# Wide filler products in TensorE's waits, an image awaited in parts, and loops that end at the convolutions

## The diff under test

`keep_clock(n)` issues n products of 128x128 weights with 512 columns into a PSUM bank whose content nobody reads. Four are issued ahead of the fifth chunk of column transforms, four ahead of the row transforms, two ahead of the mixing, two ahead of the inverse columns and one ahead of the inverse rows. The image's nine loads are counted in three parts, and VectorE waits for each part just ahead of its first statistics. The two small group products of the first norm move eight row transforms later. VectorE takes the second of the two copies of the modes from ScalarE. ScalarE's and VectorE's loops now start at the convolutions, as TensorE's does.

```diff
--- before.py
+++ after.py
@@ -110,7 +110,9 @@
 X_FIRST = 7
 ZERO_SPLIT = 8192
 X_LATE = N_XLOAD - X_FIRST
-STAT_FIRST = X_FIRST * XLOAD // ROW2
+X_PARTS = 3
+WARM = 4
+WARM_AT = 4
 ROWS_AT = 8192
 ROW_BUFS = 5
 
@@ -226,8 +228,8 @@
         w_loaded, w_ready = sem("w_loaded"), sem("w_ready")
         wd, wa = sem("wd"), sem("wa")
         xh_loaded = [sem(f"xh_loaded{i}") for i in range(ROW_BUFS)]
-        x_loaded = [sem(f"x_loaded{i}") for i in range(2)]
-        X_LOADS = (X_FIRST, N_XLOAD - X_FIRST)
+        x_loaded = [sem(f"x_loaded{i}") for i in range(X_PARTS)]
+        X_LOADS = N_XLOAD // X_PARTS
         fsum_done = sem("fsum_done")
         zero_first = sem("zero_first")
         u_stored = [sem(f"u_stored{i}") for i in range(2)]
@@ -312,7 +314,7 @@
                 for hh in range(2):
                     sp.dma_start(big[hh * IMG_C:(hh + 1) * IMG_C, i * XLOAD:(i + 1) * XLOAD],
                                  x[bass.ds(b, 1), :, hh * HALF:(hh + 1) * HALF, :]
-                                 .rearrange("b c r w -> (b c) (r w)")[:, i * XLOAD:(i + 1) * XLOAD]).then_inc(x_loaded[i >= X_FIRST], 16)
+                                 .rearrange("b c r w -> (b c) (r w)")[:, i * XLOAD:(i + 1) * XLOAD]).then_inc(x_loaded[i * X_PARTS // N_XLOAD], 16)
 
             def image(b, last):
                 for i in range(ROW_BUFS, N_CHC):
@@ -363,9 +365,16 @@
             pe.wait_ge(w_loaded, 16 * N_WEIGHTS)
             pe.wait_ge(w_ready, 2)
 
+            def keep_clock(n, bank=7):
+
+                for _ in range(n):
+                    pe.matmul(ps[bank][:, :], fe_w[:, :], exp_w[:, 0:8, :], start=True, stop=True)
+
             def transform(b, first):
 
                 for i in range(N_CHC):
+                    if i == WARM_AT:
+                        keep_clock(WARM)
                     of_buf = len(range(i % ROW_BUFS, N_CHC, ROW_BUFS))
                     pe.wait_ge(xh_loaded[i % ROW_BUFS], b * (32 * of_buf) + 32 * (i // ROW_BUFS + 1))
                     for a in range(2):
@@ -393,13 +403,14 @@
                     if ky % 8 == 7:
                         mm.then_inc(a2_ready, 1)
 
-                    if ky == 7:
+                    if ky == 15:
                         pe.wait_ge(mv_done, b + 1)
                         pe.matmul(ps[0][:, 0:1], group_avg[:, :], mv[:, 0:1], start=True, stop=True).then_inc(gm_ready, 1)
-                    if ky == 15:
+                    if ky == 23:
                         pe.wait_ge(gmd_done, b * 2 + 1)
                         pe.matmul(ps[1][:, 0:1], group_avg[:, :], gm[:, 2:3], start=True, stop=True).then_inc(gvar_ready, 1)
 
+                keep_clock(2, 3)
                 pe.wait_ge(dc_done, b + 1)
                 pe.wait_ge(a2_p, b * 4 + 4)
                 pe.wait_ge(a2_q, b * 4 + 4)
@@ -434,6 +446,7 @@
                                        start=True, stop=True, skip_group_check=True)
                     mm.then_inc(zz_ready, 1)
 
+                keep_clock(1)
                 pe.wait_ge(zz_act, b * 16 + 16)
                 pe.wait_ge(zz_dve, b * 16 + 16)
                 for i in range(N_ROW2):
@@ -538,7 +551,7 @@
                 act.wait_ge(gvar_ready, b * 2 + n)
                 act.activation(gm[:, 3:4], ps[1][:, 0:1], ACT.Sqrt, bias=eps[:, :]).then_inc(dev_done, 1)
 
-            def image(b):
+            def transform(b):
                 for i in range(N_CHC):
                     act.wait_ge(a1_ready, b * (2 * N_CHC) + 2 * i + 1)
                     act.activation(y_w[:, 0, :, :, i * CHC:(i + 1) * CHC].rearrange("p y r c -> p c r y"),
@@ -550,7 +563,6 @@
                     act.wait_ge(a2_ready, b * 4 + i + 1)
                     v = ps[4 + i][:, :].rearrange("p (y r x) -> p r x y", y=8, r=2)
                     act.activation(mode_p[:, :, i * 8:(i + 1) * 8], v[:, 0], ACT.Copy, scale=aff1[:, 0:1]).then_inc(a2_p, 1)
-                    act.activation(mode_q[:, :, i * 8:(i + 1) * 8], v[:, 1], ACT.Copy, scale=aff1[:, 0:1]).then_inc(a2_q, 1)
                 for k in range(2):
                     act.wait_ge(l1_ready, b * 2 + k + 1)
                     act.activation(o1[:, k * 512:(k + 1) * 512], ps[2 + k][:, :], ACT.Gelu, bias=mix1_bias[:, :]).then_inc(o1_done, 1)
@@ -578,6 +590,8 @@
                     at = 4 + 2 * (p % 2)
                     act.activation(feats[:, 2 * p * PIX:2 * (p + 1) * PIX], ps_all[:, at:at + 2, :].rearrange("p t x -> p (t x)"), ACT.Gelu,
                                    bias=fe_bias[:, :]).then_inc(fe_done, 1)
+
+            def convolve(b):
                 def gate_activation(i):
                     act.wait_ge(gpe, b * GPE + i + 1) if i < 4 else act.wait_ge(dcol_done, b + 1)
                     if i == 0:
@@ -604,8 +618,11 @@
                             gate_activation(i)
                 act.wait_ge(acc_done, b * USES + USES)
 
-            with act.Fori(0, B) as b:
-                image(b)
+            transform(0)
+            with act.Fori(0, B - 1) as b:
+                convolve(b)
+                transform(b + 1)
+            convolve(B - 1)
 
         @block.vector
         def _(dve):
@@ -640,8 +657,9 @@
             def statistics(i):
                 dve.bn_stats(st[:, i, :], big[:, i * ROW2:(i + 1) * ROW2]).then_inc(bn_done, 1)
 
-            def image(b):
-                own = [0]
+            own = [0]
+
+            def stepper(b):
 
                 def step(ins):
 
@@ -649,19 +667,23 @@
                     ins.then_inc(gdve, 1)
                     dve.wait_ge(gdve, b * STEPS + own[0])
 
+                return step
+
+            def transform(b):
+                own[0] = 0
+                step = stepper(b)
                 done = 0
-                dve.wait_ge(x_loaded[0], b * (32 * X_LOADS[0]) + 32 * X_LOADS[0])
                 for i in range(N_CHC):
                     dve.wait_ge(a1_ready, b * (2 * N_CHC) + 2 * i + 2)
                     dve.tensor_copy(y_w[:, 1, :, :, i * CHC:(i + 1) * CHC].rearrange("p y r c -> p c r y"),
                                     ps[2 * (i % 2) + 1][0:HALF, :].rearrange("p (c r y) -> p c r y", c=CHC, r=2)).then_inc(a1_dve, 1)
-                    while done < min(STAT_FIRST, (i + 1) * 7):
+                    upto = (0, 6, 11, 16, 21, 27, 32, N_ROW2)[i]
+                    while done < upto:
+                        if done % (N_ROW2 // X_PARTS) == 0:
+                            part = done // (N_ROW2 // X_PARTS)
+                            dve.wait_ge(x_loaded[part], b * (32 * X_LOADS) + 32 * X_LOADS)
                         statistics(done)
                         done += 1
-                dve.wait_ge(x_loaded[1], b * (32 * X_LOADS[1]) + 32 * X_LOADS[1])
-                while done < N_ROW2:
-                    statistics(done)
-                    done += 1
 
                 dve.wait_ge(bn_done, b * N_ROW2 + N_ROW2)
                 own[0] += 1
@@ -682,6 +704,11 @@
                 dve.tensor_scalar(aff1[:, 2:3], aff1[:, 0:1], 1.0, None, ALU.add).then_inc(aff1_done, 1)
 
                 step(dve.tensor_copy(s_dc[:, 0:1], aff1[0:64, 1:2]))
+                dve.wait_ge(aff1_done, b + 1)
+                for i in range(4):
+                    dve.wait_ge(a2_p, b * 4 + i + 1)
+                    v = ps[4 + i][:, :].rearrange("p (y r x) -> p r x y", y=8, r=2)
+                    dve.tensor_scalar(mode_q[:, :, i * 8:(i + 1) * 8], v[:, 1], aff1[:, 0:1], None, ALU.mult).then_inc(a2_q, 1)
                 dve.wait_ge(a2_p, b * 4 + 4)
                 dve.tensor_tensor(mode_p[0:64, 0, 0:1], mode_p[0:64, 0, 0:1], aff1[0:64, 3:4], ALU.add).then_inc(dc_done, 1)
                 for i in range(8):
@@ -789,8 +818,11 @@
                             gate_step[name]()
                             assert name != "pick" or own[0] == STEPS, own[0]
 
-            with dve.Fori(0, B) as b:
-                image(b)
+            transform(0)
+            with dve.Fori(0, B - 1) as b:
+                convolve(b)
+                transform(b + 1)
+            convolve(B - 1)
 
         @block.gpsimd
         def _(pool):
```

## The program it belongs to

```python
# layer 0, all in float32
h = group_norm(x, gn1_w, gn1_b)                      # 8 groups, whole image
xf = rfft2(h)[:, :32, :32]                           # 32 x 32 modes are kept
o1 = gelu(complex_mix(xf, w1) + b1)                  # 4 blocks of 16 channels
o2 = complex_mix(o1, w2) + b2
h = irfft2(zero-padded o2) + h
h = h + x
residual = h
feats = gelu(conv1x1(group_norm(h, gn2_w, gn2_b), fe_w, fe_b))
shared = sum(gelu(conv1x1(feats, shared_w[s], shared_b[s])) for s) / S
scores = gate(feats.mean(axis=(2, 3)))               # 16 experts
vals, idx = top_k(scores, 4)
out = shared + sum(gate_w[e] * gelu(conv1x1(feats, expert_w[e], expert_b[e])) for e)
x = out + residual
# layer 1
x = silu(layernorm(proj(mamba(tokens of x)))) + x
```

## The kernel as it stood

| | |
|---|---|
| median of 3 runs | 17733.43 us (17726.41 to 17749.55) |
| profiled execution: own time, span | 17741.13 us, 17739.3 us |
| TensorE busy | 15459.7 us (87%) |
| VectorE busy | 16524.6 us (93%) |
| ScalarE busy | 11422.1 us (64%) |
| GpSimd busy | 14968.8 us (84%) |
| mean granted TensorE clock, span | 0.943 |
| 0 to 3060 us: TensorE, VectorE, ScalarE busy | 2584.30, 2008.05, 1689.78 us |
| 0 to 3060 us: mean granted clock | 0.84 |
| 1155 to 1235 us: granted clock in each stretch of 10 or 20 us | 0.50 |

### One profiled run, no edit

The page is one execution under the profiler, slowest core; times in us unless marked ns, Lnnn a source line. Parts: engine busy times, 40 slices in busy tenths (PEclk is TensorE's granted clock), DMA queues, the critical chain, the costliest instruction groups (busy, mean ns, idle before and its releaser), DMA issues.

```text
span 17739.3 us, 271240 instructions
## 1 busy us (share of the span) xinstructions
PE 15459.7 (87%) x77068; PEld 5503.3 (31%) x77068; DVE 16524.6 (93%) x10993; ACT 11422.1 (64%) x12181; POOL 14968.8 (84%) x6836
## 2 busy tenths in 40 slices
PE   7888897888888888888888888888888888888888
PEld 4654562222222222222222222222222222222222
DVE  5667667999999999999999999999999999999999
ACT  4456556666666666666666666666666666666666
POOL 0001003999999999999999999999999999999999
PEclk9788878999999999999999999999999999999999
DMA  4322423777777777777777777777777777777776
GB/s 101 77 65 74 115 68 108 237 237 241 237 236 241 236 236 241 237 235 241 237 236 242 237 236 241 238 235 241 239 235 240 238 237 240 239 237 238 239 238 218
DMA packets 1188448, 3743.81 MB, mean 211 GB/s; under 512 B 156768, under 2 KB 257232, under 8 KB 1178960
## 3 DMA queue, kind: packets, MB, share of 16 engines
q1 hardware_dynamic: 1188176, 3740.25, 65.6%
HBM read 3550.89 MB, written 188.74 MB: 211 GB/s over the span
## 4 chain that ended last, share of the span: by engine, by line
POOL 29%; issue 23%; DMA 10%; DVE 10%; PE 6%; ACT 3%; SPq 3%; POOLq 0%; DVEq 0%; ACTq 0%
POOL m_hc L1402 18%; DMA m_hc<-c_scratch 10%; POOL m_bsb L1411 8%; DVE m_h L1382 8%; PE m_slots L1109 1%; ACT m_slots L1314 1%; POOL m_pc L1416 1%; POOL m_ost L1421 1%; SPq L1083 1%; PE m_y_ps L1117 1%; PE m_proj L1158 1%; DVE m_slots L1366 1%; PE m_proj L1159 1%; ACT m_decay L1319 1%; PE m_proj L1161 1%
## 5 line engine op out<-in xcount | busy, mean ns | idle before, releaser
L1402 POOL TENSOR_TENSOR m_hc<-m_h,m_hc 128x1024 f32<-128x1024 f32 x4608 | 10883.3, 2439 | 9.4 <-DVE m_h L1382 9.2
L1382 DVE TENSOR_TENSOR_SCAN m_h<-m_decay,m_h,m_slots 128x1024 f32<-128x1024 f32 x3168 | 7271.2, 2335 | 0.1
L1117 PE MATMUL m_y_ps<-m_hc,m_ident 64*64 64x512 f32 x36864 | 4628.7, 616 | 98.1 <-POOL m_hc L1402 88.6
L1319 ACT ACTIVATE m_decay<-m_delta,m_a_neg 128x1024 f32<-128x1024 f32 x3168 | 3501.5, 1141 | 584.8 <-DVE m_h L1382 548.9
L1366 DVE TENSOR_TENSOR m_slots<-m_du,m_slots 128x1024 f32<-128x1024 f32 x3168 | 3752.3, 1219 | 117.7 <-PE m_slots L1109 114.1
L1411 POOL TENSOR_TENSOR m_bsb<-m_du,m_bsb 128x1024 f32<-128x1024 f32 x1440 | 3551.4, 2466 | 162.9 <-DVE m_du L1393 161.9
L1109 PE MATMUL m_slots<-m_parts,m_sel 96*128 96x512 bf16 x6336 | 2055.4, 408 | 1573.4 <-DVE m_h L1382 1499.8
L1382 DVE TENSOR_TENSOR_SCAN m_h<-m_slots,m_h,m_bsb 128x1024 f32<-128x1024 f32 x1440 | 3352.1, 2328 | 0.4 <-ACT m_slots L1314 0.4
L1314 ACT ACTIVATE m_slots<-m_delta,m_a_neg 128x1024 f32<-128x1024 f32 x1440 | 1607.7, 1116 | 2542.2 <-DVE m_h L1382 2542.2
L1117 PEld LDWEIGHTS m_y_ps<-m_hc,m_ident 64*64 64x64 f32 x36864 | 1196.7, 133 | 2695.9 <-issue 2694.8
L1109 PEld LDWEIGHTS m_slots<-m_parts,m_sel 96*128 96x128 bf16 x6336 | 389.7, 99 | 4219.7 <-DVE m_h L1382 3589.1
(11 more groups left out here) (231 smaller groups left out, 18294.5 us busy)
## 6 DMA issues: line engine op xcount, KB each, us to landing
m_hc<-c_scratch SPq DMA_DIRECT2D x4608, 512.0 KB, 6.1
m_bsb<-b_scratch SPq DMA_DIRECT2D x1440, 512.0 KB, 5.1
m_u<-u_scratch SPq DMA_DIRECT2D x288, 256.8 KB, 4.0
m_u<-u_scratch SPq DMA_DIRECT2D x288, 256.5 KB, 3.6
f_big<-in_x_dram SPq DMA_DIRECT2D x144, 512.0 KB, 10.7
u_scratch<-f_big SPq DMA_DIRECT2D x288, 256.0 KB, 3.9
m_ures<-u_scratch SPq DMA_DIRECT2D x576, 128.0 KB, 4.5
out_dram<-m_ost SPq DMA_DIRECT2D x576, 128.0 KB, 2.3
```

The source lines that it names most:

```text
L1117: mm = pe.matmul(y_ps[j * C:(j + 1) * C, r, :], ident[r * C:(r + 1) * C, r * C:(r + 1) * C], hc[r * C:(r + 1) * C, n % RING, j * TOK:(j + ...
L1319: act.activation(decay[:, n % A_RING, :], delta[q][:, :, :].rearrange("p j t -> p (j t)"), ACT.Exp, scale=a_neg[:, n:n + 1]).then_inc(exp_ ...
L1382: dve.tensor_tensor_scan(h[:, n, :], a, b, h[:, n, MAC - 1:MAC], ALU.mult, ALU.add).then_inc(scan_done, 1)
L1402: pool.tensor_tensor(hc[:, n % RING, :], h[:, n, :], hc[:, n % RING, :], ALU.mult).then_inc(hc_done, 1)
```

## A guess before measuring

TensorE, mostly at half clock, sets the pace in the first layer. Seven images at -15 us give -105; with the first image's shorter wait and clock, about -140 us: 17,595 us, range 17,470 to 17,700 us.

## Measured

Run time went down by 0.83%.

The changed kernel takes 17593.22 us (17588.85 to 17598.29, 4 runs) against 17733.78 us before on the same chip: ratio 0.9917, interval 0.9906 to 0.9929. The forecast was 17,595 us.

A forecast was written before the change was run, and what follows sets the result against it.

The forecast's parts named there:

- 10 us of full clock behind each group: First layer's transforms: behind each group of fillers TensorE holds full clock 10 us, doing about 19 us of work.
- The other groups of fillers: Fillers ahead of later stages: row transforms and their fillers together -6 us an image, mixing -2, inverse columns -2.
- The image awaited in parts: Column transforms: the 3.42 us TensorE stall goes, -3.5 us an image; the first image's 29.70 us wait shrinks about 20.
- The 20 us of the first image: First image: the 29.70 us wait for the image shrinks by about 20 us.
- The clock's 14 us there: First image: the clock gives -14 us, beside the shorter wait for the image.
- Loop ends: ScalarE's 7.96 us idle gap, hidden before, now stands ahead of features' sums and convolutions; part shows, +2.5 us an image.
- The strongest way to the other side: Full clock forgotten at once behind fillers: +9 us times eight, less 20 in first image, 17,785 us; slower by over 0.2%: 0.07.

## Afterwards

### Why the prediction was right in its time and wrong in its terms

The forecast was 17,595 us and the kernel took 17,593.2 us. The direction was right, and so was the main mechanism, that wide products bring the clock back for the narrow ones behind them. That the sum came out within 2 us is luck: several terms were off in opposite directions.

**What made the kernel faster.** The main cause is one group of four wide products ahead of the fifth chunk of column transforms. The kernel with this group taken out takes 17,696.2 us (0.9983 of the time before on its chip), with it and without the other four groups 17,610.7 us (0.9932), with all 17,593.2 to 17,597.9 us (0.9917 and 0.9926). Before, the fourth image's last 352 column records ran at half clock (granted 0.50) for 57 us without a gap. The Trainium skill, "TensorE: Matmul & The Clock Gate", section "What's actually happening", says that "the default state is throttled, and activity releases the throttle". The trace agrees for the 512-column products: the first in a group start at half clock and the last run at full. It does not agree for the columns, where these 57 us of unbroken busy time released nothing. The measurement decides: being busy was not enough.

**How long the regained clock lasts: the term that was mis-sized most.** The prediction took 10 us of full clock behind each group, from the one fall that it saw after the convolutions, and so 4 us net for the group at the fifth chunk. Ahead of that fall TensorE had stood still for 1.9 us. Behind the fillers there is no gap, and the clock held for all 256 records of the stage: 21.7 us in place of 41.4 us, less 5.5 us for the fillers, 14 us an image in place of 4. With the group moved two chunks ahead the full clock lasted through 33 us of columns in the one image whose loads came in time, and in the other images behind convolutions until TensorE waited some 3 us for a load. The step that failed is that the clock would be forgotten after a fixed time.

**The other groups of fillers.** Ten us an image were forecast for those ahead of the rows, the mixing and the inverse columns. Taking these four groups out together costs 13 us in the whole run, under 2 us an image. The rows, forecast to keep their full clock for 10 us or more, lose it some 4 us after they start in the fourth image (64 records in 10.1 us, the next 64 at half clock), 3.5 to 6.8 us after over all traces with these fillers, and the fillers ahead of them and of the mixing take 3.5 and 3.7 us. Why the rows lose a clock that the columns keep is not settled; both have 64 columns a record, the rows load 96x128 weights, the columns 96x96. Before, the mixing regained the clock by itself. The inverse columns already ran at full clock in seven of eight images.

**The image awaited in parts.** VectorE now waits for the second copy of the image in three parts instead of for most of it at once. Forecast: 3.5 us an image for TensorE's stall in the columns, 20 us in the first image. The 3.5 us were the fourth image's; over the seven images behind convolutions this stall was 0.2 to 4.0 us, 2.2 us in the mean. With every filler taken out, so that this and the small moves are left, the kernel takes 17,707 us against 17,727 us before on the same chip, and the first image takes 357.7 us against 377.4 us. The 20 us of the first image were right. The clock's 14 us there were wrong: TensorE waits 8.88 us for a load one chunk behind the fillers and the clock is gone. For the later images the two traces' ordinary periods differ by some 3 us, near the mean stall, yet the medians differ by little more than the first image's part; that remainder is not settled. VectorE's share of the mode copies and the moved group products were not tried apart; they lie within the same 20 us.

**Loop ends.** The prediction charged 2.5 us an image to ScalarE's and VectorE's loops, which now turn over ahead of the convolutions. The convolutions did grow, by 4.0 us, so the direction looked right, and the cause was wrong: with these loops put back the convolutions stay at 151.4 us and the kernel takes 17,582.9 us (ratio 0.9920), the same as the changed kernel within the interval. The growth is TensorE's own. It stands still for some 3 us where its loop turns over, and in the changed kernel again for 1.0 to 2.1 us after seven more records. Its clock stays at half for 10.2 us of the stage's first 13, where it did so for 3.4 us before. With nine fillers fewer the second gap is gone and the stage takes 147.8 us; with only the four at the fifth chunk taken out it is gone too, but for one image of 1.1 us, and the stage takes 148.5 us. So the gap goes with the number of instructions added ahead, whichever group they belong to. The Trainium skill, "Runtime: NRT & Kernel Launch", section "Instruction fetch mechanics", describes a sequencer that fetches its instructions in blocks and stalls on a taken branch whose target is not in reach; the trace agrees. The profile has a queue of its own for instructions, with packets of 16 KB, and one of them lies ahead of every such gap: in the eight traces TensorE's first record behind the gap in the columns starts 2.5 to 3.0 us after such a transfer began (53 of 53), behind the loop's turn 2.5 to 3.1 us after (45 of 49, the other four 3.9 to 4.1 us), and behind the second gap 2.2 to 2.9 us after (26 of 26). The profile does not name the engine that these packets are for. The queue's line for the 3.19 us ahead of the fourth image's convolutions in the changed kernel, in which TensorE stands still (packets, MB, share of 16 engines' time):

```profile
q8 instruction: 1, 0.02, 1.8%
```

**The sum as measured.** The first image is 19.4 us shorter, the six behind it 16.9 us each and the last 23.8 us, of which 7.4 us lie in its convolutions, for which no run shows the cause. Of the 16.9 us the fillers at the fifth chunk are some 14, the stall 2, the other groups 5, and the longer convolutions take 4 back; these are estimates from the stages' times, and they add up to 17. The forecast had 15 us for each of seven images and 34 us for the first. The strongest way to the other side, fillers whose clock is forgotten at once, did not come about for the columns, and did in part for the rows.

### What to carry to other kernels

Look at the granted clock of a stage, not only at its busy share: a stage of narrow products can be busy all the time at half clock, as 57 us of the columns were, and a few wide products whose result nobody reads, put where a long run of narrow ones without waits follows, brought it back for all of that run here (5.5 us of them for 20 us). Put them where the run that follows is longest and already fed; ahead of the short stages, and of the one that loses the clock by itself, nine more products gave 0.07% here. Extra instructions also shift the places where the engine stands still for its own code, so compare the neighbouring stages before crediting a change with its own stage's gain.

### What the runs showed of the hardware that was not expected

- The clock of the column transforms has two stable ways. Over all eight traces, 56 images behind convolutions: where TensorE's gap behind the first column records was at most 0.49 us or none was shown (12 images), the full clock held every time; at 0.65 to 0.92 us it fell in 15 of 16; at 1.20 us or more it fell in all 28. No run set this gap by itself, so that it decides is argued from these counts. The one of the 16 that held, from the changed kernel's second trace:

```profile
2071.20 3.70 PE L391 MATMUL f_ps<-f_dft_h,f_xh 96*96 96x64 f32 x41
2075.82 7.53 PE L391 MATMUL f_ps<-f_dft_h,f_xh 96*96 96x64 f32 x87 [0.92 <-issue]
2083.18 11.04 PE L391 MATMUL f_ps<-f_dft_h,f_arena 96*96 96x64 f32 x128
```

- That gap sits at a fixed place in the code. The records ahead of it are 67 without fillers, 59, 49 and 41 with 4, 9 and 13 fillers: 8, 18 and 26 less, two for each filler that the first, unrolled transform holds ahead of the loop. Its length differs too, 1.5 to 2.4 us for the first three places (but for one of 0.49 us) and 0.4 to 1.2 us for the last, where in three images none is shown, which gave some images of the changed kernel a full clock from the start. Why it is shorter there is open.
- Where the clock was kept from the start, TensorE outran the loads, waited 2.8 to 5.3 us for a chunk and lost the clock behind it, so these images came out hardly shorter than the others: in the changed kernel periods of 331.6, 333.7 and 334.4 us against 334.6 to 334.9 us.
